# Eight sub-layers on one core: picks of four batches weighed in the sigmoid stage, gates of the first half in three pieces, longer bursts around the first softmax scores

## The chip, the cores and the metric

One NeuronCore of a Trainium2 chip runs the whole program in one launch. The metric is the device time of one execution in microseconds, less is better; the times are medians of several executions.

## The reference

The input is x, 8 batches of 100 tokens with 256 channels, and a context of 361 tokens per batch. Eight sub-layers follow one another, each added to x after a layer norm of it. All is float32.

```python
x = x + L0_xattn(layernorm(x), ctx)      # similarity attention both ways
x = x + L0_ffn(layernorm(x))             # gate by residual norms, softmax, top 2 of 8 experts
x = x + L1_xattn(layernorm(x), ctx)      # 16 heads of 64
x = x + L1_ffn(layernorm(x))             # ternary weights, depthwise conv
x = x + L2_xattn(layernorm(x), ctx)      # 16 heads of 16, masked softmax
x = x + L2_ffn(layernorm(x))             # top 2 of 9 experts: sum_k weight_k * expert_k(x)
x = x + L3_xattn(layernorm(x), ctx)      # 16 heads of 16, sigmoid instead of softmax, + bo
x = x + L3_ffn(layernorm(x))             # top 1 of 8 experts
```

In `L2_ffn` the two largest of nine router probabilities are normalised to sum one, and weigh what their two experts give. In `L0_ffn` the softmax of the negative residual norms is compared with 1/8, masked by its two largest and normalised; if no share of any token exceeds 1/8, the largest alone counts.

## The kernel before, in words

Each sub-layer is a stage: a block of programs for the five engines (SyncE only issues DMAs), with hand-written semaphores, closed by a barrier over all engines. Within a stage each engine runs its list in the order written. X (the residual), N (its layer norm) and NT (the norm transposed) stay in SBUF, by batch. A norm of a batch has five steps, all in the helper class `Norm` (L185): `begin` on VectorE (statistics, three instructions), `power` on POOL (the inverse root), `finish` on VectorE or POOL (N), `turn` on TensorE (two transposes into a PSUM bank), `columns` on ScalarE (bank to NT).

`spin` (L151) issues matmuls of 128 x 512 in bfloat16 that nobody reads.

**Gates** (`gated_experts`, L696). For batches b = 0 to 7 TensorE runs `project`, `middle` and `lengths`, ScalarE evacuates (`projected`) and squares, VectorE multiplies (`product`) and adds (`squared`), POOL takes roots. The four batches of a half then go through `nearest` (VectorE), `exponential` (ScalarE), `shares` (VectorE). `shares` holds three things: five instructions that normalise and compare, ending with `any_over`; `top_mask` (L679), seven instructions on up to 100 x 256; and six that mask and normalise again. For the first half VectorE runs `shares(0)` after `squared(5)` of iteration 6, ahead of `product(7)`, and ScalarE runs `exponential(0)` after its part of batch 6. For the second half all follows the last `squared`. TensorE computes `experts(0, q)` meanwhile, then the flag (L817) from both `any_over`, and VectorE waits for the flag (L911), forms W, and adds the experts by batch.

**Softmax** (`head16_softmax`, L1613). 8 batches x 16 heads, in groups of four (index Q, 32 of them). In iteration Q TensorE runs `scores(Q)` into banks 0 to 3 (L1752), `query` of the next batch where Q % 4 is 1, the transposes `turn` of the previous group's probabilities (L1760, three for a head), and `attend(Q - 3)` (L1775). VectorE takes masked maxima out of the score banks (L1853) and negates them (L1861), ScalarE exponentiates (L1928, one a head) and evacuates most transposes (L1935). `scores(Q)` waits per bank for the maxima of group Q - 1. Four spins stand behind `query(0)` and eight behind `scores(0)`. At the end (Q up to 37) the last batches are normalised, projected (L1795) and their norms transposed.

**Routed FFN** (`routed_ffn`, L2170; top 2 of 9 here). TensorE computes router logits (L2337), spins eight times, and projects the contexts of batches 0 to 4 for the later sigmoid stage (`context`, L2323 and L2328) from tiles which SyncE loads at the stage's start behind the store of N. Tokens are sorted by expert into 21 tiles; rows are gathered, multiplied with expert weights and scattered into the DRAM table `picks`. Then TensorE projects the contexts of batches 5 to 7 while SyncE reads the picks back, 8 DMAs of 200 KB, two batches and one pick each, into the weight buffers `gu[0]` and `gu[1]`. VectorE weighs them: for every batch two instructions X = picked * weight + X (L2565), then the norm. TensorE transposes the eight norms with four spins ahead of each from batch 2 on, ScalarE moves them to NT, and the barrier follows.

**Sigmoid** (`head16_sigmoid`, L1963). In iteration b TensorE runs six steps of `scores` (L2037) and `attend` (L2051), with `query(b + 1)` (L2023), `project(b - 1)` (L2064) and the transposes `turn(b - 2)` (L219) between them; `scores` and the sigmoids of ScalarE (L2153) pace each other over three pairs of banks. VectorE in iteration b: `norm.finish(b - 2)` (L213), `out(b - 1)` (L2115), `query(b + 1)` (L2107), `add(b - 1)` (L2120, with `norm.begin`). POOL adds a bias row to the values of batch b (V, six instructions, L2002), once adds the output bias to all of X (L2004), and takes `norm.power(b - 2)`.

## Time and profile before

| | us |
|---|---|
| median of 3 runs | 1264.52 |
| lowest and highest of them | 1262.9, 1276.92 |
| profiled execution | 1267.86 |
| its span, first to last instruction | 1266.1 |

The profile is of one execution. The span is what its trace covers; the 1.76 us between it and the execution's own time lie around it. PE is TensorE's matmuls, PEld its weight loads, DVE VectorE, ACT ScalarE, POOL GpSimd, SP SyncE. Matmuls are pipelined, and the end of one is modelled. PEclk is the granted clock of TensorE as a share of 2.4 GHz: 0.50 is 1.2 GHz. In the order of time the text in brackets behind a row is how long the engine was idle before it, and what released it.

### The profile page before, as it was taken

The page shows a single profiled execution, that of the slowest core. Times are in us where ns is not written, and L with a number is a line of the kernel's source. Part 1 is how long each engine was busy: PE and PEld are TensorE (multiplying, and loading weights), DVE is VectorE, ACT ScalarE, POOL GpSimd, SP SyncE. Part 2 cuts the span into 40 slices and gives each one's busy share as a digit, 9 for nine tenths or more (in the row PEclk, how much of TensorE's full clock was granted, in tenths as well). Part 3 has the DMA queues.
Part 4 walks back from the last instruction along what each step waited for, and adds up shares of the span by engine and source line. Part 5 has one row for each costly group of instructions (what it writes and reads, how often), then busy time and mean ns, then how long its engine had stood idle before and what let it go on. Part 6 is the DMA issues. An engine that isn't in the chain of part 4 may idle for free. (4 is left out here: it accounts for less than half of the span.)

```text
span 1266.1 us, 23727 instructions
## 1 busy us (share of the span) xinstructions
PE 1189.8 (94%) x8897; PEld 866.4 (68%) x8897; DVE 594.0 (47%) x1781; ACT 467.1 (37%) x1314; POOL 221.0 (17%) x301
## 2 busy tenths in 40 slices
PE   4988999999999999988989999799999989998998
PEld 3778444555555555566966776579999956657997
DVE  3543662446655666555755688432222252341221
ACT  1212002454444456442226789342222235622221
POOL 2243223000000000000221122102222115302221
PEclk9999999999999999988995899899999998999999
DMA  8405000000000000000012332359889410039991
GB/s 231 154 25 217 1 1 23 12 13 12 2 13 13 1 13 1 1 1 18 2 40 58 82 82 66 102 204 383 316 314 315 142 57 2 3 139 349 348 336 46
DMA packets 30914, 130.87 MB, mean 103 GB/s; under 512 B 5457, under 2 KB 10713, under 8 KB 25233
## 3 DMA queue, kind: packets, MB, share of 16 engines
q1 hardware_dynamic: 26994, 118.34, 26.7%
q0 software_dynamic: 3808, 11.01, 3.1%
q8 instruction: 73, 1.20, 0.4%
q14 instruction: 39, 0.32, 0.1%
HBM read 122.30 MB, written 7.05 MB: 102 GB/s over the span
## 5 line engine op out<-in xcount | busy, mean ns | idle before, releaser
L2388 PEld LDWEIGHTS psum<-XT,gu 128*128 128x128 f32 x1540 | 178.9, 193 | 3.3 <-issue 1.6
L2388 PE MATMUL psum<-XT,gu 128*128 128x128 f32 x1540 | 179.4, 277 | 1.2 <-ACT XT L2597 1.2
L2551 DVE TENSOR_TENSOR H<-G,psum 128x256 f32<-128x256 f32 x70 | 29.5, 421 | 186.1 <-ACT G L2609 186.1
L1326 ACT ACTIVATE AT<-psum 121x300 f32<-121x300 f32 x128 | 53.4, 417 | 123.4 <-PE psum L1114 123.4
L2427 PE MATMUL psum<-wd,H 128*128 128x256 f32 x420 | 96.4, 379 | 0.0
L2609 ACT ACTIVATE G<-psum 128x256 f32<-128x256 f32 x70 | 26.8, 383 | 175.2 <-PE psum L2388 175.2
L1093 PE MATMUL psum<-Wv,ctT 128*121 128x512 f32 x192 | 90.2, 596 | 0.0
L1114 PEld LDWEIGHTS psum<-ident,A 100*121 100x121 f32 x384 | 55.1, 188 | 49.0 <-DVE A L1204 23.8
L1085 PE MATMUL psum<-ctT,Wk 128*128 128x361 f32 x256 | 88.6, 472 | 0.0
L1188 DVE COPY V<-psum 121x512 f32<-121x512 f32 x48 | 33.2, 691 | 112.0 <-PE psum L1093 111.9
L207 POOL TENSOR_TENSOR norm_rstd<-norm_mv,minus_half 100x1 f32<-100x1 f32 x56 | 32.1, 572 | 303.1 <-DVE norm_mv L200 299.8
L2427 PEld LDWEIGHTS psum<-wd,H 128*128 128x128 f32 x420 | 77.1, 190 | 9.0
L1319 ACT ACTIVATE A<-psum,neg_max 100x361 f32<-100x361 f32 x128 | 71.7, 560 | 17.3 <-DVE neg_max L1195 17.2
L1760 PEld LDWEIGHTS psum<-ident,A 100*121 100x121 f32 x384 | 56.6, 209 | 30.6 <-ACT A L1928 21.8
L1760 PE MATMUL psum<-ident,A 100*121 100x100 f32 x384 | 71.7, 313 | 5.1 <-ACT A L1928 5.1
L1928 ACT ACTIVATE A<-A,neg_top 100x361 f32<-100x361 f32 x128 | 74.8, 588 | 0.0
L1853 DVE CUSTOM_DVE_ANT_0 A<-psum,mask 100x361 f32<-100x361 f32 x128 | 62.8, 529 | 18.4 <-PE psum L1752 16.2
L1114 PE MATMUL psum<-ident,A 100*121 100x100 f32 x384 | 65.3, 284 | 2.5 <-DVE A L1204 2.5
L225 ACT ACTIVATE NT<-psum 128x200 f32<-128x200 f32 x56 | 18.6, 337 | 117.8 <-PE psum L219 117.7
L1195 DVE TENSOR_REDUCE neg_max<-psum 100x2 f32<-100x722 f32 x64 | 57.8, 904 | 4.8 <-PE psum L1106 4.0
L1131 PEld LDWEIGHTS psum<-AT,V 121*64 121x64 f32 x768 | 35.9, 140 | 33.4 <-issue 31.3
L1064 POOL TENSOR_TENSOR rstd<-mv,minus_half 100x1 f32<-100x1 f32 x8 | 4.4, 549 | 309.7 <-DVE mv L182 309.7
(346 smaller groups left out, 2135.0 us busy)
## 6 DMA issues: line engine op xcount, KB each, us to landing
gu<-in_gu SPq DMA_DIRECT2D x35, 1408.0 KB, 8.9
wd<-in_down SPq DMA_DIRECT2D x35, 768.0 KB, 8.1
ctT<-in_ctT SPq DMA_DIRECT2D x24, 363.0 KB, 3.4
V<-in_ctv SPq DMA_DIRECT2D x8, 726.0 KB
ctk<-in_ctk SPq DMA_DIRECT2D x8, 363.0 KB
gu<-in_ctT SPq DMA_DIRECT2D x8, 363.0 KB, 6.8
We<-in_We SPq DMA_DIRECT2D x1, 2048.0 KB
w<-in_w SPq DMA_DIRECT2D x2, 1024.0 KB, 13.7
```

The lines of the kernel that those rows point to most:

```text
L1085: ins = pe.matmul(unit(name)[:, 0:KV], w["Wk"][:, k, m * P:(m + 1) * P], ctT[b % 2][:, k, 0:KV], start=k == 0, stop=k == KD - 1)
L1093: ins = pe.matmul(unit(name)[0:KT, :], ctT[b % 2][:, k, t * KT:(t + 1) * KT], w["Wv"][:, k, 512 * c:512 * (c + 1)], start=k == 0, stop=k = ...
L1114: ins = pe.transpose(unit(name)[0:KT, t * S:(t + 1) * S], A[n % 4][:, t * KT:(t + 1) * KT], core.ident[0:S, 0:S])
L1131: ins = pe.matmul(unit(name)[64 * c:64 * c + 64, 0:S], V[b % 2][:, t, at:at + 64], AT[(2 * p + c) % 4][:, t, :], start=t == 0, stop=t == N ...
L1195: dve.tensor_reduce(neg_max[:, part], banks[:, :, 0:KV], AX.X, ALU.max, negate=True).then_inc(max_ready.sem, 1)
L1319: act.activation(A[n % 4][:, 0:KV], ps[n % 4][0:S, 0:KV], ACT.Exp, bias=neg_max[:, n % 4:n % 4 + 1], accum_out=total[:, n % 4:n % 4 + 1]). ...
L1326: act.activation(AT[n % 4][:, :, :], unit(("t", n))[0:KT, 0:NKT * S].rearrange("p (t s) -> p t s", t=NKT), ACT.Copy).then_inc(act_done.sem, 1)
L1760: ins = pe.transpose(unit(name)[0:KT, t * S:(t + 1) * S], A[n % 16][:, t * KT:(t + 1) * KT], core.ident[0:S, 0:S])
L1853: dve.tensor_tensor_reduce(A[n % 16][:, 0:KV], ps[g][0:S, 0:KV], mask[b % 2][:, :], 1.0, LOWEST, ALU.mult, ALU.max, top[:, n % 16:n % 16 + ...
L1928: act.activation(A[n % 16][:, 0:KV], A[n % 16][:, 0:KV], ACT.Exp, bias=neg_top[:, n % 16:n % 16 + 1], accum_out=total[b % 2][:, m, c, g:g ...
L2388: ins = pe.matmul(out, weights[:, k, :], XT[t % 2][:, k, :], start=k == 0, stop=k == KD - 1)
L2427: ins = pe.matmul(ps[4 + t % 2][:, 0:D], H[t % 2][:, c, :], wd[t % NW][:, c, :], start=c == 0, stop=c == NC - 1)
```

## The change

It has three parts.

Gates: `shares` is split into `shares`, `highest` (the mask) and `kept` (the last six instructions). For the first half `shares(0)` moves to iteration 5, behind `nearest(0)`, `exponential(0)` one batch earlier on ScalarE, `highest(0)` stands where `shares(0)` stood, and `kept(0)` behind the last `squared`.

Softmax: 14 spins instead of 8 behind `scores(0)`; 4 behind `scores(1)` and `scores(2)`, and 2 between their transposes in two places each; 3 and 12 ahead of the last norm's transposes at Q = 37.

Routed FFN and sigmoid: the picks get SBUF tensors of their own (`core.picked`, `core.pick_weight`) which live on. The routed stage weighs and norms batches 0 to 3 only (`NEAR = 4`), without spins. The sigmoid stage has a second `Norm`, `norm_in`, with first batch 4: VectorE weighs and begins batch b + 4 at the end of iteration b = 0 to 3 and finishes it at the start of the next, POOL takes its power behind `norm.power(b - 2)`, TensorE transposes it and ScalarE moves it two iterations later. The output bias is added by VectorE per batch instead of once by POOL.

```diff
@@ gated_experts, VectorE
                     if b == GB + 1:
                         nearest(0)
+                        shares(0)
                     if b == GB + 2:
-                        shares(0)
+                        highest(0)
                 squared(NB - 1)
+                kept(0)
                 nearest(1)
                 shares(1)
+                highest(1)
+                kept(1)
@@ ScalarE
-                    if b == GB + 2:
+                    if b == GB + 1:
                         exponential(0)
@@ head16_softmax, TensorE
-                    if Q == 0:
-                        spin(core, pe, ps[6], 8)
+                    if Q < 3:
+                        spin(core, pe, ps[6], (14, 4, 4)[Q])
...
                         turn(4 * Q - 4)
+                    if 1 <= Q < 3:
+                        spin(core, pe, ps[6], 2)
...
                         turn(4 * Q - 3)
+                    if 1 <= Q < 3:
+                        spin(core, pe, ps[6], 2)
+                    if Q == QUADS + 5:
+                        spin(core, pe, ps[0], 3)
                     if Q >= 9 and s == 1:
                         unit_free(pe, ("n", b - 2))
+                        if b - 2 == NB - 1:
+                            spin(core, pe, ps[0], 12)
@@ head16_sigmoid, POOL
-                    if b == 0:
-                        pool.tensor_tensor(X[:, :, :], X[:, :, :], pair(core.rows[0:S, L3_BO, :], NB),
-                                           ALU.add).then_inc(bias_added.sem, 1)
                     if b >= 2:
                         norm.power(pool, b - 2)
+                    if b + NEAR < NB:
+                        norm_in.power(pool, b + NEAR)
@@ TensorE
                 def turn(b):
...
+                    if NEAR <= b + NEAR < NB:
+                        pe.wait_ge(norm_in.nt_ready.sem, b + 1)
...
+                def turn_in(b):
+                    pe.wait_ge(x_ready.sem, b - NEAR + 1)
+                    norm_in.turn(pe, b, ps[7])
...
+                        if t == 0 and 2 <= b < NB - NEAR + 2:
+                            turn_in(b + NEAR - 2)
@@ VectorE
+                def weighed(b):
+                    weigh_picks(core, dve, chain, back, b)
+                    norm_in.begin(dve, chain, b)
...
                 def add(b):
+                    chain.step(dve.tensor_tensor(X[:, b, :], X[:, b, :], core.rows[0:S, L3_BO, :], ALU.add))
...
                 for b in range(NB):
+                    if 0 < b <= NB - NEAR:
+                        norm_in.finish(dve, b + NEAR - 1)
...
                     if b > 0:
                         add(b - 1)
+                    if b + NEAR < NB:
+                        weighed(b + NEAR)
@@ ScalarE
+                            if m == 0 and t == 1 and 2 <= b < NB - NEAR + 2:
+                                norm_in.columns(act, b + NEAR - 2, ps[7])
@@ new, called by both stages
+def weigh_picks(core, dve, chain, back, b):
+    dve.wait_ge(back[b // 2].sem, 32)
+    for k in range(2):
+        chain.step(dve.scalar_tensor_tensor(core.X[:, b, :], core.picked[k][:, b * D:(b + 1) * D],
+                                            core.pick_weight[:, k * NB + b:k * NB + b + 1], core.X[:, b, :], ALU.mult, ALU.add))
@@ routed_ffn, TensorE (POOL, VectorE and ScalarE: range(NEAR) likewise)
-                    for b in range(NB):
-                        if b >= 2:
-                            spin(core, pe, ps[6], 4)
-                        if b >= 4:
-                            pe.wait_ge(norm.nt_ready.sem, b - 3)
-                        norm.turn(pe, b, ps[b % 4])
+                    for b in range(NEAR):
+                        norm.turn(pe, b, ps[b])
```

## Rows read from the trace of the kernel before

**Rows 1.** Windows: stretch; its length; busy time (instructions) by engine; PEclk, DMA, GB/s

```profile
124.00:130.50 6.50, 4.01 (x12) 2.32 (x12) 2.87 (x14) 0.06 (x1) 3.27 (x2) 0.50 0.00 0
...
666.60:670.00 3.40, 2.08 (x17) 1.48 (x15) 1.88 (x7) 3.32 (x10) 1.43 (x1) 0.99 0.74 206
670.00:706.00 36.00, 35.52 (x252) 25.21 (x252) 17.65 (x69) 20.25 (x66) 1.79 (x2) 0.50 0.22 57
708.00:802.00 94.00, 91.15 (x1163) 66.37 (x1161) 77.30 (x306) 84.72 (x269) 21.14 (x24) 1.00 0.26 64
813.00:820.00 7.00, 7.00 (x35) 5.35 (x35) 1.96 (x7) 0.26 (x1) 0.34 (x2) 0.50 0.88 265
```

**Rows 2.** Order of time, gate stage: start, length, engine, line, out<-in [idle before]

```profile
120.89 0.18 DVE L870 TENSOR_REDUCE small<-RW 100x4 f32<-100x32 f32 x1
...
121.86 0.41 DVE L687 TENSOR_TENSOR above<-RW 100x256 f32<-100x256 f32 x1
...
124.56 0.19 DVE L877 TENSOR_TENSOR over<-over,top 100x32 f32<-100x32 f32 x1
...
125.87 0.57 DVE L849 TENSOR_TENSOR YV<-yT,psum 128x400 f32<-128x400 f32 x1
...
127.84 8.46 PE L787 MATMUL psum<-We,NT 128*100 128x512 f32 x16
...
130.00 0.19 DVE L862 TENSOR_REDUCE small<-R 100x4 f32<-100x32 f32 x1 [1.75 <-POOL R L736]
...
136.69 0.16 DVE L911 TENSOR_SCALAR flag<-psum 100x1 f32<-100x1 f32 x1 [1.01 <-PE psum L817]
```

**Rows 3.** Order of time, softmax: spins, exponentials of heads 8 and 36, two negations

```profile
662.49 1.90 PE L155 MATMUL psum<-identb 128*128 128x512 bf16 x8
...
674.74 0.59 ACT L1928 ACTIVATE A<-A,neg_top 100x361 f32<-100x361 f32 x1
...
713.68 0.59 ACT L1928 ACTIVATE A<-A,neg_top 100x361 f32<-100x361 f32 x1
...
721.11 0.17 DVE L1861 TENSOR_SCALAR neg_top<-top 100x4 f32<-100x4 f32 x1
...
736.50 0.17 DVE L1861 TENSOR_SCALAR neg_top<-top 100x4 f32<-100x4 f32 x1
```

**Rows 4.** Order of time, last norm of softmax and start of the routed FFN

```profile
810.64 0.56 PE L219 MATMUL psum<-ident,N 100*128 100x100 f32 x2 [3.45 <-POOL N L213]
...
812.03 5.47 PE L2337 MATMUL psum<-Wr,NT 128*100 128x9 f32 x32 [0.83 <-PEq L1688]
...
820.21 0.71 PEld L2323 LDWEIGHTS psum<-gu,L_Wk 128*128 128x128 f32 x3 [0.19 <-DMA gu<-in_ctT]
```

**Rows 5.** Order of time, end of the routed FFN: weighing of batch 3, last context, power, last norm

```profile
1028.14 1.00 DVE L2565 SCALAR_TENSOR_TENSOR X<-gu,weight,X 100x256 f32<-100x256 f32 x2
...
1028.54 2.75 PE L2328 MATMUL psum<-L_Wv,gu 128*121 128x256 f32 x12
...
1030.08 0.65 POOL L207 TENSOR_TENSOR norm_rstd<-norm_mv,minus_half 100x1 f32<-100x1 f32 x1 [1.46 <-DVE norm_mv L200]
...
1040.32 0.34 ACT L225 ACTIVATE NT<-psum 128x200 f32<-128x200 f32 x1 [0.70 <-PE psum L219]
```

**Rows 6.** Order of time, one steady batch of the sigmoid stage

```profile
1078.10 2.56 POOL L2002 TENSOR_TENSOR V<-V_all,rows 121x128 f32<-121x128 f32 x6 [2.72 <-PE psum L2051]
...
1084.39 0.41 DVE L213 TENSOR_SCALAR N<-X,norm_mv,norm_rstd 100x256 f32<-100x256 f32 x1 [0.66 <-POOL norm_rstd L207]
...
1086.82 0.39 PE L219 MATMUL psum<-ident,N 100*128 100x100 f32 x2
...
1087.03 0.37 DVE L2115 COPY OT<-psum 128x200 f32<-128x200 f32 x1 [2.23 <-PE psum L2051]
1087.08 2.55 POOL L2002 TENSOR_TENSOR V<-V_all,rows 121x128 f32<-121x128 f32 x6 [2.73 <-PE psum L2051]
...
1088.76 0.55 PE L2051 MATMUL psum<-AS,V 121*32 121x100 f32 x16
```

More of the change, by code:

```diff
@@ L185, with __init__ @@
 class Norm:
-    def __init__(self, st, name="norm"):
-        self.core = st.core
+    def __init__(self, st, name="norm", first=0):
+        self.core, self.first = st.core, first
         self.stats, self.mv, self.rstd = st.sb(f"{name}_stats", [S, 2, 6]), st.sb(f"{name}_mv", [S, 2, 2]), st.sb(f"{name}_rstd", [S, 2])
@@ L195, in begin @@
         j, X = b % 2, self.core.X
-        if b >= 2:
-            dve.wait_ge(self.n_ready.sem, b - 1)
+        if b - self.first >= 2:
+            dve.wait_ge(self.n_ready.sem, b - self.first - 1)
         chain.step(dve.bn_stats(self.stats[:, j, :], X[:, b, :]))
@@ L216, in turn @@
     def turn(self, pe, b, bank, made=None):
-        pe.wait_ge(self.n_ready.sem, b + 1)
+        pe.wait_ge(self.n_ready.sem, b - self.first + 1)
         for k in range(KD):
@@ L867, in shares @@
                     group = slice(g * GB, (g + 1) * GB)
-                    rw, first = RW[:, group, :], top1[:, group, :]
+                    rw = RW[:, group, :]
                     dve.wait_ge(e_ready.sem, g + 1)
@@ L874, in shares, with highest, kept @@
                     dve.tensor_reduce(any_over[:, g:g + 1], over[:, :, :], AX.XY, ALU.max).then_inc(any_ready.sem, 1)
-                    top_mask(dve, chain, rw, GB, E, (1, 2), above[:, :, :, :], same[:, :, :, :], rank[:, :, :],
-                             (first, top2[:, :, :]), core.below[:, 0:E, 0:E])
+                def highest(g):
+                    group = slice(g * GB, (g + 1) * GB)
+                    top_mask(dve, chain, RW[:, group, :], GB, E, (1, 2), above[:, :, :, :], same[:, :, :, :], rank[:, :, :],
+                             (top1[:, group, :], top2[:, :, :]), core.below[:, 0:E, 0:E])
+                def kept(g):
+                    group = slice(g * GB, (g + 1) * GB)
+                    rw = RW[:, group, :]
                     chain.step(dve.tensor_tensor(over[:, :, :], over[:, :, :], top2[:, :, :], ALU.mult))
@@ L951 @@
 LAG_T, LAG_V = 3, 5
+NEAR = 4
 def head64_attention(core, io):
@@ L1974, in head16_sigmoid @@
         OT = [st.sb(f"OT{j}", [P, KD, S]) for j in range(2)]
-        norm, own = Norm(st), st.event()
-        zeroed, bias_added = st.event(), st.event()
+        norm, norm_in, own = Norm(st), Norm(st, "in", NEAR), st.event()
+        zeroed = st.event()
+        back = core.soft_events[0][2:2 + NB // 2]
         q_psum, q_ready, v_ready, s_psum, sig_ready, av_psum, ot_ready, o_psum, x_ready = (st.event() for _ in range(9))
@@ L2209, in routed_ffn @@
         Y = [st.sb(f"Y{j}", [TS, D]) for j in range(2)]
-        picked = [gu[k][0:S, :, :].rearrange("s k u -> s (k u)") for k in range(top)]
         FRONT, CONTEXTS = (5, NB) if top == 2 else (0, 0)
@@ L2432, in _ @@
                 if norm:
-                    for b in range(NB):
-                        if b >= 2:
-                            spin(core, pe, ps[6], 4)
-                        if b >= 4:
-                            pe.wait_ge(norm.nt_ready.sem, b - 3)
-                        norm.turn(pe, b, ps[b % 4])
+                    for b in range(NEAR):
+                        norm.turn(pe, b, ps[b])
             @block.vector
@@ L2561, in _ @@
                 down(TN - 1)
-                for b in range(NB if top == 2 else 0):
-                    dve.wait_ge(back[b // 2].sem, 16 * top)
-                    for k in range(top):
-                        dve.scalar_tensor_tensor(X[:, b, :], picked[k][:, b * D:(b + 1) * D], weight[:, k * NB + b:k * NB + b + 1],
-                                                 X[:, b, :], ALU.mult, ALU.add).then_inc(x_ready.sem, 1)
-                        dve.wait_ge(x_ready.sem, top * b + k + 1)
-                    norm.begin(dve, chain, b)
-                    if b > 0:
-                        norm.finish(dve, b - 1)
-                if norm:
-                    norm.finish(dve, NB - 1)
+                if norm:
+                    for b in range(NEAR):
+                        weigh_picks(core, dve, chain, back, b)
+                        norm.begin(dve, chain, b)
+                        if b > 0:
+                            norm.finish(dve, b - 1)
+                    norm.finish(dve, NEAR - 1)
             @block.scalar
@@ L2617, in _ @@
                 if norm:
-                    for b in range(NB):
-                        norm.columns(act, b, ps[b % 4])
+                    for b in range(NEAR):
+                        norm.columns(act, b, ps[b])
 def routed_ffn_2(core, io):
@@ L2694, in program @@
                 core.V_all = ctx.enter_context(nc.sbuf_tensor("V_all", [KT, NB, NKT * D], F32))
+                core.picked = [ctx.enter_context(nc.sbuf_tensor(f"picked{k}", [S, NB * D], F32)) for k in range(2)]
+                core.pick_weight = ctx.enter_context(nc.sbuf_tensor("pick_weight", [S, 2 * NB], F32))
         with Stage(core) as st:
```

16 lines of the change are left out of this document (7 added, 9 removed).

## The prediction

> **What bounds the kernel now.** I read the page first, its slices of the span: TensorE is busy almost throughout, and its granted clock is full but for a few slices, most of them around the softmax stage. A busy TensorE at half clock is what I looked for next, in windows by stage: in the softmax stage, from 670 to 706 us, the clock is 0.50 (1.2 GHz) while PE is busy 35.52 of 36 us; from 708 to 802 it is 1.00 (2.4 GHz) [rows 1]. Just before it fell, PE was busy 2.08 of 3.40 us with short work (six-fold transposes and a query). The same table has two smaller low stretches that the change touches: 124 to 130.5 in the gate stage and 813 to 820 at the start of the first routed FFN. Then I read the order of time at the four places which the diff touches: the gates [rows 2], the first softmax scores [rows 3], the seam from softmax to routed FFN [rows 4], the seam from routed FFN to sigmoid [rows 5] and one batch in the steady part of the sigmoid stage [rows 6]. The chain of waits reaches back only to 1124 us and says nothing here. Stages are closed by a barrier, so a gain inside one is kept by all that follow unless a later stage waits for a transfer issued earlier; those transfers are issued at their own stage's start, and move with it.
>
> **Gates in three pieces: -2.3 us.** Before, the work on the first four batches stands in one block on VectorE: five instructions of `shares` from 120.89, the mask from 121.86, six instructions of the rest from 124.56, and only at 125.87 the product that TensorE waits for [rows 2]. The change puts `shares` ahead, into the gap before batch 6's product, and the last six behind the last `squared`. Left in the block is the mask, 124.56 - 121.86 = 2.70 us; the product starts 0.97 + 1.31 = 2.28 us earlier, at 123.6. POOL's root of batch 7 queues behind the root of batch 6 on POOL itself, so it too moves by 2.28 and no more. The six instructions moved (1.31 us) fall into VectorE's wait for that root, 1.75 us [rows 2]. `exponential(0)` now stands one batch earlier on ScalarE and holds up batch 6's evacuation; TensorE asks for that only after it has projected batch 7, which takes longer: it costs nothing, with little margin. At the end VectorE had waited 1.01 us for the flag, behind 16 expert matmuls that took 8.46 us, partly at half clock [rows 2, 1]. Whether these end earlier by more than 2.28 depends on the clock after a pause which shrinks from 4.2 to 1.9 us: if it stays up, 16 take about 6.9 us and the gain is 2.28 + 1.01 = 3.3; if it falls as before and returns as late as before, the flag comes only 1.2 us earlier. I take 2.3 between them.
>
> **Bursts around the first scores: -12.5 us.** Eight spins took 1.90 us [rows 3], the end of the last included, so some 0.22 each at full clock. The six more behind scores 0 end near 665.5, when VectorE has just freed the last bank for scores 1: they cost nothing, since those scores were paced by it. The eight at Q=1 cost 0.9 us before `query(1)` (VectorE's second pair of maxima waits for it, ScalarE does not: it is still working off the first four heads behind its table load) and about 0.1 us on each transpose. At Q=2 four plus two plus two stand ahead of the transposes ScalarE waits for, 0.9 to 1.7 us; against that the scores and transposes between them take half the time they took at half clock. I put the two equal: the exponential of head 8 starts at 674.7 as before (674.2 to 675.5). From there the clock decides. Before, heads 8 to 36 took 713.68 - 674.74 = 38.94 us. At full clock four heads take (736.50 - 721.11)/4 = 3.85 us [rows 3], 28 heads 26.95. The difference is 12.0; with the clock up in the last 7 us of both and a pipeline that starts with fewer side jobs (no norms, no spreads yet) 13. I take 12.5, if the clock holds. For it speaks that in the steady part ScalarE is the pace-setter, TensorE pauses in every group of four heads, and the clock stays at 1.00 for 94 us all the same [rows 1]; the spins fill exactly the stretch which is thinner than that. Next late is ScalarE, busy 84.72 of 94 us.
>
> The trace has PE 99% busy at 1.2 GHz for 36 us without a rise [rows 1]. The Trainium skill (TensorE: Matmul & The Clock Gate, What's actually happening) says that activity releases the throttle, and that for modeling "the ramp penalty is <1% of a typical kernel span". By the first half the low stretch should have ended by itself within a few us, and these spins would be worth 2 or 3 us; by the second, at most 12.7 us. This case's row disagrees with the first half, so the sum goes by the row.
>
> **Spins at the end of the softmax stage: +1.5 us.** Fifteen spins, 3.2 us, stand where PE sat idle 3.45 us before the last norm's transposes [rows 4]; they end within 0.1 us of it. They keep the clock up: the router matmuls (5.47 us at half clock) and the eight spins behind would be done some 4 us sooner. But the next matmul already waited 0.19 us for the first context transfer, at 820.2 [rows 4], and that transfer is tied to the stage's start. So nothing is gained; PE now stands still for some 3.7 us, and if the clock falls there the contexts behind it start at half speed (a context of 5.2 us costs up to 3.4 more). Bounds 0 to +3.4; nearest is the pause of about that length ahead of 124 us, after which the clock was low. That pause also had little work ahead of it, this one has dense spins, so I take 1.5, the middle.
>
> **Picks of four batches moved: -7.9 + 2.0 us.** Before, the last transposed norm left ScalarE at 1040.66 [rows 5]. After, the stage ends with four: VectorE has batch 3 weighed at 1029.14, its statistics at 1030.0, POOL's power at 1030.7, the norm at 1031.2; TensorE is through its last context at 1031.3 and needs 1 us for four pairs of transposes, ScalarE ends at 1032.75. That is 7.9 us less, bound by contexts and VectorE alike. The picks' DMAs only change their target.
>
> The sigmoid stage takes the rest, in batches 0 to 3: on VectorE two products and sums (1.00 us for the pair [rows 5]) and 0.84 us of statistics, a norm (0.41), and in every batch the bias row (0.42), which falls into the wait for the projection. PE is busy all the time there and sets the period, 1087.08 - 1078.10 = 8.98 us a batch [rows 6]. In one of them: statistics end at 1083.73 (0.66 before the norm at 1084.39). Then weighing and new statistics to 1085.6, POOL 0.66, the new norm to 1086.7, the old norm to 1087.15: TensorE takes it at 1086.82 today, so 0.35 us late, which a new pair of transposes ahead (0.32) nearly covers. VectorE's output copy had 2.23 us of slack and slips 0.2. POOL: the power of batch b+4 stands ahead of the next V additions (2.55 us). The ones which `attend` asks for at 1088.76 started at 1078.10; now they start at 1086.3 and end at 1088.85. It just fits, since TensorE is late by 0.35 anyway. ScalarE has one more copy, 0.34, four times. Sum: 4 x 0.38 + 0.5 for ScalarE = 2.0. Bounds: 1.3 (four transposes alone) and 7.5 (all of VectorE's 1.9 exposed in four batches).
>
> These products read two SBUF operands beside POOL's power: that took 0.65 us there [rows 5], where the sigmoid stage has 0.66 for it with both hand-overs [rows 6], so some 0.1 less for itself. By the Trainium skill (SBUF — State Buffer, Who interferes with whom) such a pair excludes each other entirely, so each power could hold a product by 0.55, four times 2.2 us. The trace shows 0.1 on POOL and products of 1.00 the pair: I count 0.1.
>
> **Sum.** -2.3 - 12.5 + 1.5 - 5.9 = -19.2 us. From the profiled execution, 1267.86 (span 1266.1 and 1.76 around it), that is 1248.7. It lies 3.3 above the median of the runs, 1264.52; part of that may be a longer low stretch, which would vanish with it, part not: I forecast the middle of 1248.7 and 1245.3, 1247.0, with 1241 to 1251.5 for this case.
>
> **Rivals.** (a) The spins do not hold the clock: it falls anyway around the third group. Then the 12.5 is lost and the spins at Q=2 cost double, 3.5 us: -2.3 + 1.5 - 5.9 + 3.5 = -3.2, 1263 (1255 if it falls for a shorter time). For it: before, eight spins did not help, and PE had been busy six tenths when it fell. Chance 0.22. (b) The sigmoid stage gives all back: the moved work shows in full, through the norm or through POOL's V additions which hold `attend`; +7.5 in place of +2.0, 1252.5. Against it stand 2.23 us of slack. Chance 0.10. (c) Slower than before: the clock falls as in (a) and comes back later. Each group of four heads at 1.2 GHz costs (38.94 - 26.95)/7 = 1.7 us more. From 1263 two groups more make it slower than before, nine give 1277; the end of the low stretch had no visible cause, so it could. Chance 0.05. The forecast has 0.63.
>
> A measurement can tell about 1% (12.6 us) from no change. Forecast and the lower half of (b) lie beyond it: faster 0.65; (a), the rest of (b) and a little of the forecast within: 0.31; slower 0.04. The range, 1240 to 1261, leaves out half of (a) and (c).
>
> **What would show it.** Granted clock 1.00 from 666 to 720 us and 3.8 us per group from the third on; if it reads 0.50 there, the main step is wrong. VectorE's wait for the flag gone or smaller, product of batch 7 2.3 us earlier. First context still waiting for its transfer, now 3 to 4 us. The routed stage ending 7.9 us sooner after its last context; sigmoid batches 2 to 5 at 9.3 to 9.5 us, the others at 8.98; POOL's V additions waiting for VectorE's statistics. A total above 1255 would mean that the clock fell again.

## The result, and the profile after

The kernel after takes 1258.18 us (median of 18 executions, 1254.61 to 1263.81), the kernel before in the same rounds 1268.21 (18, 1256.29 to 1277.4): ratio 0.9946, 95% interval 0.9923 to 0.997. This ratio, like those below, is formed from the executions in the faster of the program's two states alone and is not the quotient of the two medians (0.9921). The forecast was 1247.0, by a sum of 19.2 us, some 1.5%; what came is 0.54%, which lies within the 1% that the text called no change. The profiled execution has a span of 1262.1 us; it took 1263.81, the longest of the 18 and 5.6 us above their median.

Where the time went is read from the two traces, stretch by stretch, each from one event to the next. Heads are counted from 0: the exponential at 713.68 us, which [rows 3] and the prediction call that of head 36, is the 36th, that of head 35.

| stretch | before | after | difference |
|---|---|---|---|
| start to exponential of head 0 | 667.04 | 660.82 | -6.22 |
| head 0 to head 35 | 46.64 | 32.58 | -14.06 |
| to the last projection of the softmax stage | 92.41 | 92.42 | 0 |
| to the counts of the picks | 24.56 | 26.07 | +1.51 |
| to the first transposes behind the last context | 200.48 | 198.90 | -1.58 |
| to the sigmoid stage's first query | 12.10 | 3.54 | -8.56 |
| to its last X addition | 78.08 | 101.23 | +23.15 |
| to the end of the span | 144.79 | 146.54 | +1.75 |
| sum | 1266.10 | 1262.10 | -4.00 |

One row spoils it: the sigmoid stage, for which the prediction had +2.0. Of the first row 1.4 us lie in the gate stage itself, and what stands ahead of it took 1.5 more. The rest came in stages that the change doesn't touch, where the clock differs: from the forming of W (L914 before, L925 after) to the exponential of head 0 it is 529.7 us before and 523.4 after. Windows of 50 us in it, before and then after:

```profile
550.00:600.00 50.00, 41.94 (x325) 33.35 (x325) 25.40 (x75) 12.66 (x34) 2.11 (x8) 0.83 0.04 12
```

```profile
550.00:600.00 50.00, 41.29 (x377) 34.24 (x377) 29.72 (x87) 13.65 (x33) 2.35 (x8) 0.97 0.04 12
```

In the experiments below, two further kernels have the gates as before (531.0 and 531.6 us for this stretch), and eight further ones those of the change (523.2 to 527.6). The gates are the only difference up to there that goes with it. So this part may belong to the gates too, through the clock of later stages; how is not shown, and no run has the gates alone.

The first scores, in order of time on ScalarE (to be read beside [rows 3]; heads 0, 8 and 35):

```profile
660.82 0.60 ACT L1950 ACTIVATE A<-A,neg_top 100x361 f32<-100x361 f32 x1
...
667.96 0.59 ACT L1950 ACTIVATE A<-A,neg_top 100x361 f32<-100x361 f32 x1
...
693.40 0.59 ACT L1950 ACTIVATE A<-A,neg_top 100x361 f32<-100x361 f32 x1
```

Head 8 to head 35 takes 25.44 us where it took 38.94. Windows of the same stage show why, and what happens at its end (us, then busy time of PE, PEld, DVE, ACT and POOL, the granted clock, the DMA share, GB/s):

```profile
660.00:694.00 34.00, 33.78 (x387) 23.49 (x383) 27.70 (x108) 30.60 (x97) 5.07 (x6) 1.00 0.32 85
694.00:786.00 92.00, 87.79 (x1136) 63.85 (x1129) 72.75 (x285) 80.82 (x257) 20.56 (x24) 1.00 0.26 65
786.00:792.00 6.00, 5.05 (x27) 2.60 (x27) 1.71 (x10) 0.34 (x1) 1.78 (x2) 1.00 0.00 0
792.00:796.00 4.00, 4.00 (x31) 3.31 (x31) 0.69 (x3) 0.12 (x1) 0.34 (x2) 0.71 0.85 237
796.00:804.00 8.00, 7.18 (x14) 3.42 (x13) 5.50 (x11) 0.71 (x2) 0.00 (x0) 0.51 0.98 369
```

1.00 from 660 to 792, where [rows 1] has 0.50 for 36 us. Then it falls all the same, and in the order of time of PE the contexts start at half speed, behind their transfer (4.97 us for what takes 2.68 at full clock):

```profile
786.76 3.40 PE L155 MATMUL psum<-identb 128*128 128x512 bf16 x15
790.28 0.39 PE L219 MATMUL psum<-ident,N 100*128 100x100 f32 x2
791.50 3.55 PE L2383 MATMUL psum<-Wr,NT 128*100 128x9 f32 x32 [0.83 <-PEq L1702]
794.90 3.57 PE L155 MATMUL psum<-identb 128*128 128x512 bf16 x8
799.30 4.97 PE L2369 MATMUL psum<-gu,L_Wk 128*128 128x363 f32 x8 [0.82 <-DMA gu<-in_ctT]
```

The gates, on PE and DVE (answering [rows 2]): the wait for batch 7's product is 1.92 us and not 4.19, the sixteen experts' matmuls behind it take longer than the 8.46 before, and the wait for the flag has grown from 1.01 to 1.78.

```profile
122.99 0.79 PE L777 MATMUL psum<-halves,YV 128*100 128x2 f32 x8
125.69 1.49 PE L777 MATMUL psum<-halves,YV 128*100 128x2 f32 x8 [1.92 <-DVE YV L849]
127.04 9.29 PE L787 MATMUL psum<-We,NT 128*100 128x512 f32 x16
136.71 0.16 DVE L922 TENSOR_SCALAR flag<-psum 100x1 f32<-100x1 f32 x1 [1.78 <-PE psum L817]
137.39 0.28 DVE L925 SCALAR_TENSOR_TENSOR W<-RW,flag,top 100x64 f32<-100x64 f32 x1
```

Now the sigmoid stage. Order of time on POOL, DVE and PE in its third turn; [rows 6] is the same place before:

```profile
1043.37 0.55 POOL L207 TENSOR_TENSOR in_rstd<-in_mv,minus_half 100x1 f32<-100x1 f32 x1 [13.95 <-DVE in_mv L200]
1043.89 2.58 POOL L2025 TENSOR_TENSOR V<-V_all,rows 121x128 f32<-121x128 f32 x6
1046.43 0.55 POOL L207 TENSOR_TENSOR norm_rstd<-norm_mv,minus_half 100x1 f32<-100x1 f32 x1
```

```profile
1041.36 0.15 DVE L200 TENSOR_SCALAR norm_mv<-norm_mv 100x1 f32<-100x1 f32 x1
1041.43 0.99 DVE L2213 SCALAR_TENSOR_TENSOR X<-picked,pick_weight,X 100x256 f32<-100x256 f32 x2
...
1043.14 0.15 DVE L200 TENSOR_SCALAR in_mv<-in_mv 100x1 f32<-100x1 f32 x1
...
1047.01 0.41 DVE L213 TENSOR_SCALAR N<-X,norm_mv,norm_rstd 100x256 f32<-100x256 f32 x1 [2.52 <-POOL norm_rstd L207]
```

```profile
1044.37 0.55 PE L2073 MATMUL psum<-AS,V 119*32 119x100 f32 x16
1047.57 0.56 PE L219 MATMUL psum<-ident,N 100*128 100x100 f32 x2 [2.65 <-DVE N L213]
1048.07 1.04 PE L2059 MATMUL psum<-Qm,K_all 32*121 32x200 f32 x8
...
1063.09 0.36 PE L219 MATMUL psum<-ident,N 100*128 100x100 f32 x2 [2.22 <-DVE N L213]
...
1078.20 0.57 PE L219 MATMUL psum<-ident,N 100*128 100x100 f32 x2 [2.77 <-DVE N L213]
```

Read it backwards. PE stands 2.65 us ahead of a transpose for a norm; DVE makes that norm at 1047.01 because the power for it ended at 1046.98; its variance had lain ready since 1041.51. POOL took it five microseconds late: ahead of it in POOL's queue stand six V additions (2.58 us), and ahead of those the power of the other, new norm, for which POOL had waited 13.95 us, since DVE makes that variance only at the very end of its turn. Nothing is slow here, only the order. Three turns have such a pause, 7.64 us in all; but the stage lost 23. The windows show the rest:

```profile
1042.00:1044.00 2.00, 2.00 (x48) 1.33 (x42) 1.23 (x5) 1.76 (x5) 0.63 (x2) 1.00 0.04 8
1044.00:1048.00 4.00, 1.35 (x26) 0.74 (x22) 1.18 (x3) 1.08 (x3) 2.98 (x7) 0.78 0.00 0
1048.00:1056.00 8.00, 8.00 (x65) 5.26 (x68) 1.83 (x6) 2.13 (x5) 0.00 (x0) 0.50 0.01 2
1056.00:1064.00 8.00, 5.78 (x108) 3.56 (x104) 3.80 (x12) 4.27 (x10) 3.60 (x8) 0.93 0.00 1
1064.00:1068.00 4.00, 4.00 (x40) 2.81 (x32) 1.58 (x5) 0.90 (x2) 0.00 (x0) 0.50 0.01 4
```

The first pause is followed by a stretch in which PE is busy all the time at 0.50: 65 matmuls in 8 us, where 1042 to 1044 has 48 in 2. The second is followed by another (1064 to 1068), and behind the third the clock is low too.

### The profile page after: what moved, and what is told of

The parts are those of the page before. It is cut to its first block and busy times, and to the rows that moved or that the text cites. A ratio compares the mean times of both kernels' runs of the same rounds, so it can differ in the third digit from the quotient of the medians.

```text
span 1262.1 us, 23767 instructions
## 1 busy us (share of the span) xinstructions
PE 1189.0 (94%) x8910; PEld 861.8 (68%) x8910; DVE 597.4 (47%) x1789; ACT 467.3 (37%) x1314; POOL 216.1 (17%) x300
## 5 line engine op out<-in xcount | busy, mean ns | idle before, releaser
L1128 PEld LDWEIGHTS psum<-ident,A 100*121 100x121 f32 x384 | 54.4, 185 | 49.6 <-DVE A L1218 24.5
L207 POOL TENSOR_TENSOR norm_rstd<-norm_mv,minus_half 100x1 f32<-100x1 f32 x52 | 29.4, 566 | 285.3 <-DVE norm_mv L200 282.4
L1774 PE MATMUL psum<-ident,A 100*121 100x100 f32 x384 | 65.0, 286 | 3.6 <-ACT A L1950 3.6
L1774 PEld LDWEIGHTS psum<-ident,A 100*121 100x121 f32 x384 | 50.2, 184 | 26.2 <-ACT A L1950 15.3
L1128 PE MATMUL psum<-ident,A 100*121 100x100 f32 x384 | 64.6, 281 | 3.2 <-DVE A L1218 3.2
L225 ACT ACTIVATE NT<-psum 128x200 f32<-128x200 f32 x56 | 18.4, 338 | 120.1 <-PE psum L219 119.9
L2192 ACT ACTIVATE AS<-psum 121x400 f32<-121x400 f32 (+1 forms) x96 | 43.1, 501 | 42.5 <-PE psum L2059 41.8
L787 PE MATMUL psum<-We,NT 128*100 128x512 f32 x128 | 58.5, 612 | 0.0
```

The costliest lines, as they stand in the source:

```text
L787: ins = pe.matmul(ps[2 + q][0:S, :], NT[:, k, token(b)], w["We"][:, k, q * 512:(q + 1) * 512], start=k == 0, stop=k == KD - 1)
L1128: ins = pe.transpose(unit(name)[0:KT, t * S:(t + 1) * S], A[n % 4][:, t * KT:(t + 1) * KT], core.ident[0:S, 0:S])
L1774: ins = pe.transpose(unit(name)[0:KT, t * S:(t + 1) * S], A[n % 16][:, t * KT:(t + 1) * KT], core.ident[0:S, 0:S])
```

## The experiments

Theory A: the gain was lost to the order of POOL's instructions, which makes three pauses, and to the clock that falls behind each. Rival B: the work added on DVE (1.9 us a turn) makes the turns long by itself. Rival C: the gain was never there, because the bursts or the moved picks bring little. All times are medians; a ratio is that to the kernel before in the same rounds. The sigmoid stage is read in one profiled execution of each, from its first query to its last X addition, and "turns" are the distances between X additions:

| kernel | stage, us | to first addition | turns 2 to 5 |
|---|---|---|---|
| before | 78.08 | 21.31 | 8.91, 8.98, 8.99, 8.97 |
| after | 101.23 | 25.89 | 15.53, 14.98, 14.55, 9.30 |
| after, once more | 95.04 | 22.12 | 15.53, 13.48, 13.61, 9.31 |
| power one turn later | 79.91 | 21.72 | 9.30, 9.31, 9.30, 9.30 |
| norm's power first | 81.26 | 22.21 | 9.60, 9.59, 9.59, 9.30 |
| first bursts alone (stage as before) | 75.99 | 19.21 | 8.92, 8.98, 8.99, 8.99 |
| after, waits filled | 94.24 | 21.77 | 15.53, 12.26, 12.06, 11.63 |
| power later, no end burst | 85.38 | 26.45 | 10.03, 9.30, 9.31, 9.30 |
| the same with end burst, start filled | 77.69 | 19.49 | 9.31, 9.30, 9.31, 9.30 |
| start filled, no end burst | 77.75 | 19.55 | 9.30, 9.31, 9.30, 9.31 |
| start filled, bursts in the logits | 77.92 | 19.72 | 9.30, 9.31, 9.30, 9.30 |

**The new norm's power one turn later.** The order of two instructions on one engine, nothing else.

```diff
                     if b >= 2:
                         norm.power(pool, b - 2)
-                    if b + NEAR < NB:
-                        norm_in.power(pool, b + NEAR)
+                    if 0 < b <= NB - NEAR:
+                        norm_in.power(pool, b + NEAR - 1)
```

> The kernel after, but POOL takes the power of the second norm (in_rstd) of batch b+3, not b+4, behind norm_rstd of batch b-2, so that no V addition stands behind something that DVE makes only at the end of its turn. Theory A (POOL's order: in_rstd of batch b+4 comes 14 us late and holds the V additions of the next turn, and norm_rstd stands behind these): the four pauses of 2.2 to 2.8 us ahead of the transposes L219 go, and the clock's falls behind them with them; the sigmoid stage takes 83 to 87 us and not 104.7, and the kernel runs 18 to 21 us below the kernel after, near 1238. Theory B (the added DVE work itself makes the turns long): the turns stay at 14 to 15 us, the stage within 3 us of 104.7.

Measured: 1245.36 us (1238.65 to 1256.48), ratio 0.9844 (0.9797 to 0.989), 13 below the kernel after, where 18 to 21 were expected. The expectation was taken from the trace of the longest execution of after; from that trace to this one the span does shrink by 18.4. The pauses are gone and the turns take 9.30 us with the same work on DVE; B falls. The stage takes 79.9. The expectation measured it to the first router logits of the next stage (104.7 in after, 81.6 before); so measured it is 83.4, within the 83 to 87 expected. POOL, in order of time:

```profile
1039.96 0.72 POOL L207 TENSOR_TENSOR norm_rstd<-norm_mv,minus_half 100x1 f32<-100x1 f32 x1 [2.91 <-DVE norm_mv L200]
1041.74 0.55 POOL L207 TENSOR_TENSOR in_rstd<-in_mv,minus_half 100x1 f32<-100x1 f32 x1 [1.06 <-DVE in_mv L200]
1043.48 2.53 POOL L2025 TENSOR_TENSOR V<-V_all,rows 121x128 f32<-121x128 f32 x6 [1.20 <-PE psum L2073]
```

Each power now starts as soon as its variance is there, and the V additions wait for PE only. The first takes 0.72 us and not 0.55: it runs beside DVE's two products.

**The old norm's power ahead of the V additions.** The other way to mend it: the new norm's power stays at the end.

```diff
                     if b >= 2:
+                        norm.power(pool, b - 2)
                         pool.wait_ge(av_psum.sem, 48 * (b - 1))
...
-                    if b >= 2:
-                        norm.power(pool, b - 2)
                     if b + NEAR < NB:
                         norm_in.power(pool, b + NEAR)
```

> The kernel after, but norm_rstd of batch b-2 stands ahead of the six V additions of batch b, and in_rstd of batch b+4 stays at the end. Theory A: norm_rstd is then ready before the V additions, so the first kind of pause (2.65 us at 1047.57) goes, but the V additions still start only after in_rstd at the end of a turn, 2.58 us of them before attend may start; a pause of 0 to 2 us stays there, turns of 9 to 11 us, the stage 84 to 95 us, the kernel 10 to 20 us below the kernel after. Theory B (the DVE work is too long): turns stay at 14 to 15 us. If it was only the V additions being late, this one gains nothing and only the first run does.

Measured: 1246.07 (1242.14 to 1250.57), ratio 0.9855 (0.9811 to 0.9899). Turns of 9.6 us, a pause of 0.25 left, and 12 us below the kernel after, as expected. So the late V additions alone cost 0.3 us a turn; it was the norm queued behind them that cost the rest.

**The picks alone.** Gates and all bursts as before; only the moved picks stay (on the kernel after, cut to its core):

```diff
                     if b == GB + 1:
                         nearest(0)
-                        shares(0)
                     if b == GB + 2:
+                        shares(0)
                         highest(0)
+                        kept(0)
                 squared(NB - 1)
-                kept(0)
...
-                    if Q < 3:
-                        spin(core, pe, ps[6], (14, 4, 4)[Q])
+                    if Q == 0:
+                        spin(core, pe, ps[6], 8)
...
-                    if Q == QUADS + 5:
-                        spin(core, pe, ps[0], 3)
...
-                        if b - 2 == NB - 1:
-                            spin(core, pe, ps[0], 12)
```

> Only the moved picks are left of the change: gates, bursts of the softmax stage and of its end as before. By the trace of after: the end of the routed stage gives back 7.9 us, the sigmoid stage takes 104.7 for 81.6, the last stage up to 1.7 more, so the kernel is 14 to 18 us slower than before, ratio 1.011 to 1.014. The rival, that the lost gain lies elsewhere (bursts that bring nothing over all), has this kernel within 5 us of before.

Measured: 1274.39 (1261.44 to 1284.2), ratio 1.0048 (1.0009 to 1.0088). Slower, but 6 us and not 14 to 18, and the interval (1 to 11 us) doesn't shut out the rival's 5 us by itself. The profiled execution took 1284.2 us, ten more than the median, so no length is taken from its trace; but the pauses are there, 2.65, 2.05 and 2.77 us. The expectation took its 23 us from the one trace of after; the same kernel once more shows 17, and 17 less 8.6 is within this interval.

**The first bursts alone**, on the kernel before:

```diff
-                    if Q == 0:
-                        spin(core, pe, ps[6], 8)
+                    if Q < 3:
+                        spin(core, pe, ps[6], (14, 4, 4)[Q])
...
                         turn(4 * Q - 4)
+                    if 1 <= Q < 3:
+                        spin(core, pe, ps[6], 2)
...
                         turn(4 * Q - 3)
+                    if 1 <= Q < 3:
+                        spin(core, pe, ps[6], 2)
```

> The kernel before with only the longer bursts around the first softmax scores. If the softmax stage's 14.06 us between the exps of heads 0 and 36 come from the clock that the bursts hold: 1.00 in that stretch from 662 on, 32 to 33 us and not 46.6, and the kernel 11 to 14 us faster, ratio 0.989 to 0.991. The rival, that this stretch holds its clock by what came before (the clock differed at 550 to 590 us too, where nothing was changed): 1.00 there in some executions only, and a gain of 0 to 6 us.

Measured: 1256.17 (1250.52 to 1261.32), ratio 0.9911 (0.9882 to 0.9939), a gain of 11 us. The clock is 1.00 from 664 to 776, and head 8 to head 35 takes 25.45 us. In all ten traces with the bursts this stretch takes 25.44 to 25.46 us; in the two without them the clock is 0.50 there (before, and the picks alone, 0.50 from 680 to 696). C falls for the bursts. For the picks it falls by traces alone: the end of the routed stage takes 3.4 to 4.3 us in all ten traces with them moved and 12.1 and 12.6 in the two without. No run has them alone with POOL's order mended.

**The kernel after once more, and with its waits filled.** The second tells the standing still from the clock: eleven matmuls of the identity where PE waits, behind a wait for the sigmoid that frees their bank.

```diff
                         pe.wait_ge(norm_in.nt_ready.sem, b + 1)
+                    if 1 <= b < 4:
+                        pe.wait_ge(sig_ready.sem, 12 * (b + 2) + 4)
+                        spin(core, pe, ps[0], 11)
                     norm.turn(pe, b, ps[7])
```

> The kernel after itself, once more, for a second trace of it and a comparison on the same chip as the next three. If the three pauses ahead of L219 are a matter of the order of POOL's instructions, they stand in this execution too (7 to 8 us of idle behind the N of DVE, turns of 14 to 15.5 us, the stage 95 to 102 us from the first query to the last X addition). If the loss was one execution's bad clock, the stage is under 85 us here.

> The kernel after, with POOL's late order kept, but PE fills the three waits of 2.2 to 2.8 us ahead of L219 with 11 matmuls of the identity each (2.4 us at full clock). It tells apart what of the 21.3 us (101.2 against 79.9 from the first query to the last X addition) is the standing still and what the clock that falls behind it. Theory A (7.6 us are pauses, some 13 us the half clock behind them): no slice at 0.50 between 1044 and 1084, the stage 87 to 91 us, the kernel 9 to 14 us below the kernel after. Theory B (the late V additions and norms make the turns long whatever the clock is): turns stay at 14 to 15 us, within 3 us of the kernel after.

Measured: once more 1257.29 (1251.3 to 1260.93), ratio 0.9929 (0.9895 to 0.9963), with the three pauses again (2.65, 2.00, 2.78 us). Filled 1258.87 (1256.62 to 1261.7), ratio 0.9946 (0.9912 to 0.998): no gain, against the expected 9 to 14 us. The trace shows that the fill was put one batch late: the pauses stand ahead of the transposes of batches 0, 1 and 2, the bursts ahead of those of 1, 2 and 3. The first pause stayed as it was (turn 15.53), and the third burst filled no wait and cost its 2.33 us (11.63 against 9.30). The two that met a pause show what was asked. PE in order of time, and the clock (first lines the unfilled pause, then a filled one):

```profile
1044.82 0.57 PE L219 MATMUL psum<-ident,N 100*128 100x100 f32 x2 [2.65 <-DVE N L213]
1045.31 1.04 PE L2059 MATMUL psum<-Qm,K_all 32*121 32x200 f32 x8
...
1058.25 2.55 PE L155 MATMUL psum<-identb 128*128 128x512 bf16 x11
1060.64 0.34 PE L219 MATMUL psum<-ident,N 100*128 100x100 f32 x2
1060.91 0.61 PE L2059 MATMUL psum<-Qm,K_all 32*121 32x200 f32 x8
```

```profile
1044.00:1052.00 8.00, 7.18 (x61) 5.00 (x62) 2.26 (x7) 2.13 (x5) 0.22 (x1) 0.53 0.00 0
...
1056.00:1080.00 24.00, 23.79 (x351) 14.60 (x350) 10.24 (x31) 12.51 (x30) 10.33 (x23) 1.00 0.01 2
```

A filled turn takes 12.2 us, one without pause 9.3, one with pause and fall 13.5 to 15.5. So a pause costs up to 2.9 us by itself (the burst is a little longer than the wait at the first place, and leaves 0.21 at the second) and 1.3 to 3.3 by the clock behind it, which differs between executions. Three of them make 8.7 us and, over the two traces of after, 8.5 and 6.0 by the clock; the first addition, which comes 4.2 and 0.4 us later than in the mended kernel, makes up the rest of the 21.3 and 15.1.

**Without the fifteen at the end of the softmax stage** (POOL's order mended):

```diff
-                    if Q == QUADS + 5:
-                        spin(core, pe, ps[0], 3)
...
-                        if b - 2 == NB - 1:
-                            spin(core, pe, ps[0], 12)
```

> The first run's kernel (POOL's order mended) without the fifteen matmuls of the identity at the end of the softmax stage. Theory A (they neither hold the clock nor lie on the path alone: from the last projection to the counts of the picks before had 24.6 us, the kernels with them 26.0, a kernel without them but with an earlier fall 27.0): within 3 us of the first run, ratio 0.982 to 0.988. The rival, that they buy a clock at 1.00 through the router's logits: 3 to 5 us slower than the first run.

Measured: 1242.28 (1241.38 to 1249.15), ratio 0.9822 (0.9782 to 0.9863), not to be told from the one with them (0.9844), as expected. From the last projection to the counts of the picks it takes 24.96 us; with them it was 26.02 to 26.15 in five traces, but 24.12 in one more, the next kernel's. The first context runs at 2.88 us for eight and not 4.97: without the burst it is the router's logits that run slowly (5.47 us), behind which PE doesn't wait for the transfer.

**The sigmoid stage's start filled** (POOL's order mended, the fifteen kept):

```diff
                     for b in range(NEAR):
                         norm.turn(pe, b, ps[b])
+                    spin(core, pe, ps[5], 3)
...
                         scores(b, 0, t)
+                        if b == 0:
+                            spin(core, pe, ps[6], 2)
...
                         scores(b, 1, t)
+                        if b == 0 and t == 0:
+                            spin(core, pe, ps[6], 4)
```

> The first run's kernel, with the start of the sigmoid stage filled in the manner of the softmax stage: three matmuls of the identity behind the last transposes of the routed stage, two behind each of the first three scores of batch 0, four ahead of the second query. If the clock's fall there (0.50 from 1018 to 1032 in the first run) comes from the waits of PE for the sigmoids: 1.00 through the first turn, the first X addition 18 to 19 us behind the first query and not 21.7, the kernel 2 to 5 us faster than the first run. The rival, that the fall comes from the 2.6 us of PE between the stages, which nothing fills: the fall stays and the kernel is 0 to 2 us slower.

Measured: 1240.22 (1238.34 to 1242.13), ratio 0.9809 (0.9769 to 0.985). The same stretch in the kernel without the fill, then in this one:

```profile
1018.00:1031.00 13.00, 12.75 (x115) 8.28 (x113) 4.63 (x14) 5.47 (x13) 8.69 (x15) 0.51 0.01 2
```

```profile
1018.00:1031.00 13.00, 11.98 (x188) 7.49 (x188) 3.74 (x11) 8.09 (x20) 9.55 (x18) 1.00 0.01 3
```

The clock holds; the first addition comes 19.5 us behind the first query (half a microsecond later than expected), and in the next two kernels 19.6 and 19.7, where it was 21.7 to 26.5 in six traces with the change and without the fill. Two things limit this. The stage of before has no fill either, and its first addition comes at 21.3 us in one trace and at 19.2 in another (the first bursts alone), so the clock sometimes stays up there without it. And the interval of the ratio overlaps with that of the kernel without the fill (0.9797 to 0.989): a gain of the whole kernel by the fill is not shown. PE's pause between the stages is still 2.17 us (2.59 without the three matmuls ahead of it). It can bring the clock down by itself: in the last kernel below the first query already took 1.99 us, where it takes 1.11 at full clock. But with the fill behind it the first addition comes no more than 0.2 us later even then.

**The same without the fifteen, and with bursts in the logits.** The first takes the fifteen away again, by the same lines as above; the second puts twelve back in the wait for the last norm and one ahead of each batch's logits.

```diff
+                        if b - 2 == NB - 1:
+                            spin(core, pe, ps[0], 12)
                         norm.turn(pe, b - 2, unit(("n", b - 2)))
...
                 for b in range(NB):
+                    if FRONT:
+                        spin(core, pe, ps[7], 1)
                     for k in range(KD):
```

> The kernel with POOL's order mended and the sigmoid stage's start filled, without the fifteen matmuls of the identity at the end of the softmax stage. If each part does by itself what its trace showed (start filled 4 to 7 us, end unfilled 1 us), it runs at 1238 to 1241, ratio 0.978 to 0.983. The rival, that the run without the end's matmuls looked faster by chance: 1 to 3 us slower than the kernel that has them.

> The same, but with twelve matmuls of the identity in the wait for the last norm of the softmax stage and one ahead of each batch's router logits. If the clock falls at 794 because PE does only narrow work there (32 matmuls of 9 columns in 3.6 to 5.5 us), it holds now: the logits 5 us with their eight matmuls between, the contexts at 2.7 us for eight from the first on, from the last projection to the counts of the picks 22 to 24 us and not 25 to 26. The rival, that the fall comes from the stage change ahead of it or that the transfers of the contexts set the time: 25 to 27 us, and the kernel 0 to 2 us slower than the run without.

Measured: 1242.16 (1238.08 to 1246.02), ratio 0.9776 (0.9735 to 0.9817), and 1239.7 (1235.33 to 1242.87), ratio 0.9761 (0.972 to 0.9801). Both intervals overlap with those of the fill with the fifteen, so none of the three is called the best; each beats both the kernel before and the kernel after. The first lies just outside its expectation (1238 to 1241, ratio 0.978 to 0.983), above by its time and below by its ratio, which decides nothing between it and its rival. In the second, the stretch to the counts of the picks takes 24.94 us, as without the fifteen (24.96, 24.93): the clock fell even though each batch's logits had a matmul of 512 columns ahead. The first of that run's two expectations (22 to 24 us) failed, and the stretch came out at the lower end of the rival's 25 to 27 us; the rival's slower kernel did not come.

## Why the prediction was wrong

- **The step that failed** is the sigmoid stage's term, "POOL: the power of batch b+4 stands ahead of the next V additions (2.55 us) ... It just fits". It timed that chain from a turn of the kernel before and saw rightly that the V additions would wait for DVE's statistics. It did not go on to what stands behind them on POOL, the power of the old norm; for the old norm it wrote "to 1087.15", by DVE's work alone. The trace has it at 1047.01 + 0.41, 2.5 us later in the turn than DVE was free. It followed the wait to `attend` on PE, and not to POOL's next instruction.
- **The size**: the term was +2.0 with bounds 1.3 to 7.5; it measured +23.15 and, in the second trace, +17.0, both against the one trace of before. Rival (b) named the place ("through the norm or through POOL's V additions"), at +7.5 and a chance of 0.10. Three standstills of 2.9 us are 8.7, near its price. What it lacked is the clock: the text had priced a pause's fall in two other stages and in this one not at all. Its sign, "a total above 1255 would mean that the clock fell again", held, in the stage that had no price for it.
- With POOL's order mended the same term is +1.8 (79.91 - 78.08), turns 9.30 for 8.98: 4 x 0.32 against the 4 x 0.38 of the text. The rest of the term hangs on the stage's start, which the same code ran through in 21.3 and 19.2 us; against the second trace of the old stage it is +3.9. And that kernel gains 1.56%, some 19.8 us of its median of before, where the sum said 19.2. So the other terms came out right together. That is in part luck: the sum has nothing for the 4.8 us in stages ahead of the softmax that the first row of the table holds beside the gates. One by one:
- **First bursts** -12.5: measured -14.06 in the trace (head 8 to 35: -13.5), -11 by the run that has them alone. The text took 28 heads for the stretch of 38.94 us, which has 27 (head 8 to 35); with 27 its own price, 3.85 us for four, gives 13.0 and not 12.0. The exponential of head 8 comes 7.14 us after that of head 0, before 7.70. Rival (a) is out.
- **End of the softmax stage** +1.5: measured +1.51. That the figure fits so well is luck: the same stretch takes 24.1 to 26.2 us in six traces with the fifteen matmuls, and 24.6 in before but 27.0 in the kernel with the first bursts alone, where nothing there was changed. What the reason given said is seen in the trace: transfer tied to the stage's start, contexts behind it at half clock. That the logits and the eight matmuls behind them would be done some 4 us sooner held for 1.9 of the logits (3.55 for 5.47).
- **Picks out of the routed stage** -7.9: measured -8.56, and -7.8 to -8.7 in the other traces.
- **Gates** -2.3, bounds -1.2 to -3.3: from PE's last product ahead of the wait to W it takes 14.40 us (137.39 - 122.99), before 15.84 (137.36 - 121.52), a gain of 1.4; eight further traces with the change have 14.40 to 14.76, two without it 15.87 and 17.52. What may come to it in later stages (6.3 us in the trace, 529.7 less 523.4) the text did not look for. The wait shrank by 2.27 as worked out; the sixteen matmuls gave 0.8 back, and the flag came near the lower bound's case, "if it falls as before and returns as late as before".
- **POOL beside DVE's products**: by the trace without the late order the power takes 0.72 us beside the products and 0.55 alone, 0.17 more, and the products stay at 0.99 the pair. The text counted 0.1, and the measured row is near that. The Trainium skill (SBUF — State Buffer, Who interferes with whom) calls the shared ports an exclusive lock; the 0.55 that the text worked out by it for each time did not come.
- The expected total was also drawn 1.7 us down towards the median of three executions of before. The later rounds have before at 1267 to 1273, so that step went the wrong way, by little. In rival (c) nine groups at 1.7 us from 1263 make 1278 and not 1277, which changes nothing.

What stays open: why the last stage, from the sigmoid stage's last X addition on, differs between traces (144.8 us before, 145.8 in the kernel with the first bursts alone, 144.0 to 147.5 with the change), so that the +1.75 of the table can't be put down to the change; why the stages between the gates and the softmax differ by 4.4 us between executions of kernels that are the same there; and whether the gates shorten them.

## What to carry to other kernels

When an instruction that waits for a late value is put into an engine's queue, follow the queue behind it to its second and third entry, through every engine that these release, round to the next turn of the loop. Here a 0.55 us power, placed too early, held 2.58 us of additions and through them a norm whose input had been ready for 5 us; a turn of the loop later it holds nothing. And where a trace shows the clock falling behind pauses, price a pause at about twice its length: here turns with a pause of 2.0 to 2.8 us were 4.2 to 6.2 us longer. Look for such pauses in every stage which the change makes tighter.

## What the runs showed of the hardware

- Pauses of 2.0 to 2.8 us among the sigmoid stage's matmuls (119 by 32 and 32 by 121) each came with a fall of the clock to 1.2 GHz, within the pause or less than 1.5 us behind it; the longest lasted some 10 us (1046 to 1056 in after), though PE was busy without a break in most of it (8.00 of 8 us at 0.50). With a burst of wide matmuls of the identity in the same waits the clock stayed at 2.4 GHz (1.00 from 1056 to 1080).
- At the start of the sigmoid stage the clock was 0.50 for 18 us (1020 to 1038) with PE busy 17.87 of them:

```profile
1020.00:1038.00 18.00, 17.87 (x200) 11.65 (x204) 5.38 (x16) 6.88 (x17) 6.17 (x14) 0.50 0.01 2
```

  With ten matmuls of 512 columns behind the first four scores, and three ahead of the stage, it was 1.00 throughout in one trace; in two others it was low at the first query (0.57 from 1016 to 1020, 0.61 from 1010 to 1014) and 1.00 and 0.99 in the 14 us behind. The stage's own work, then, keeps a full clock (turns of 9.3 us at 1.00 for 60 us in the mended kernel), and didn't win it back here for 18 us. The Trainium skill (TensorE: Matmul & The Clock Gate, What's actually happening) has activity release the throttle; the filled start agrees with that (1.00), the 17.87 busy us at 0.50 don't.
- The seam to the first routed stage is the exception: there bursts ahead of and between the logits did not hold the clock (0.56 from 792 to 796 with both), and no run found out why.
